# Storing four blocks of F and forming the inner sums at their use; accumulating writes to y_out; W_down cast in DRAM

**Profile.** The page is one execution under the profiler, slowest core; times in us unless marked ns, Lnnn a source line. Parts: engine busy times, 40 slices in busy tenths (PEclk is TensorE's granted clock), DMA queues, the critical chain, the costliest instruction groups (busy, mean ns, idle before and its releaser), DMA issues.

```text
span 2867.7 us, 35645 instructions; the slowest of 8 cores (2825.4 to 2867.7 us)
## 1 busy us (share of the span) xinstructions
PE 2770.2 (97%) x12976; PEld 1259.5 (44%) x12976; DVE 1523.6 (53%) x1767; ACT 695.5 (24%) x810; POOL 109.2 (4%) x209
## 2 busy tenths in 40 slices
PE   5999999998999999999999999998999989999898
PEld 3544444443444444444444444443444434444344
DVE  3332456665665666666666666651223435434575
ACT  3343233333333333333333333310000100000000
POOL 1000000000000000000000000000000000000000
PEclk8999999999999999999999999999999999999999
DMA  9642158567787765657475646679956786678895
GB/s 205 191 152 84 56 115 187 172 177 195 190 187 194 179 201 132 198 167 187 138 199 160 199 137 194 176 238 302 290 158 218 269 289 243 221 273 262 284 339 193
DMA packets 281547, 570.29 MB, mean 199 GB/s; under 512 B 17664, under 2 KB 196128, under 8 KB 253600
## 3 DMA queue, kind: packets, MB, share of 16 engines
q1 hardware_dynamic: 223632, 358.14, 43.6%
q0 software_dynamic: 29520, 151.14, 17.4%
q10 hardware_dynamic: 28224, 58.73, 6.2%
HBM read 341.29 MB, written 205.82 MB: 191 GB/s over the span
## 4 chain that ended last, share of the span: by engine, by line
PE 84%; DMA 9%; DVE 4%; issue 2%; SPq 1%; ACT 1%; DVEq 0%; POOL 0%; ACTq 0%; POOLq 0%
PE ps L368 48%; PE ps L445 10%; PE ps L452 10%; PE ps L304 9%; PE ps L399 5%; DMA y_out<-ot 3%; DMA xt<-x_full 2%; DMA wraw<-wd 1%; DMA t_scr<-wt 1%; DMA f_scr<-FB 1%; PE ps L290 1%; SPq L1102 1%; DMA ys_scr<-xs 1%; PE ps L279 0%; DVE FB L859 0%
## 5 line engine op out<-in xcount | busy, mean ns | idle before, releaser
L368 PE MATMUL ps<-T,wop 128*128 128x512 f16 x2048 | 459.3, 383 | 21.0 <-ACT sA L544 21.0
L368 PE MATMUL ps<-X,wr 128*128 128x512 f16 x2048 | 452.7, 379 | 0.0
L368 PE MATMUL ps<-X,wop 128*128 128x512 f16 x2048 | 452.5, 379 | 0.0
L445 PE MATMUL ps<-Wb,F 128*128 128x512 f16 x1568 | 350.9, 382 | 21.6 <-DVE vB L947 17.3
L452 PE MATMUL ps<-Wb,F 128*128 128x512 f16 x1568 | 348.4, 381 | 0.0
L368 PEld LDWEIGHTS ps<-T,wop 128*128 128x128 f16 x2048 | 201.4, 99 | 269.3 <-issue 33.1
L368 PEld LDWEIGHTS ps<-X,wop 128*128 128x128 f16 x2048 | 200.4, 98 | 241.6
L368 PEld LDWEIGHTS ps<-X,wr 128*128 128x128 f16 x2048 | 200.3, 98 | 241.8 <-issue 0.7
L445 PEld LDWEIGHTS ps<-Wb,F 128*128 128x128 f16 x1568 | 153.5, 98 | 210.2 <-issue 28.2
L399 PE MATMUL ps<-wo,ysT 128*128 128x512 bf16 x1024 | 225.4, 384 | 15.2 <-DVE ot L871 15.2
L452 PEld LDWEIGHTS ps<-Wb,F 128*128 128x128 f16 x1568 | 154.1, 98 | 187.0 <-issue 3.8
(11 more groups left out here) (108 smaller groups left out, 2225.2 us busy)
## 6 DMA issues: line engine op xcount, KB each, us to landing
F<-f_scr SPq DMA_DIRECT2D x98, 1024.0 KB, 6.9
wr<-wgu POOLq DMA_DIRECT2D x64, 1024.0 KB, 7.8
f_scr<-FB SPq DMA_DIRECT2D x64, 896.0 KB, 9.0
f_scr<-SO SPq DMA_DIRECT2D x48, 896.0 KB, 11.3
t_scr<-wt SPq DMA_DIRECT2D x64, 512.0 KB, 9.2
Wb<-t_scr POOLq DMA_DIRECT2D x16, 2048.0 KB, 12.6
Wb<-wd POOLq DMA_DIRECT2D x12, 2048.0 KB, 12.0
xb<-x_full SPq DMA_DIRECT2D x18, 1024.0 KB, 7.7
```

Of the source, the lines that this page charges most:

```text
L368: inst = TE.matmul(bank(2 * pb + h), lhs[:, kt, :], rhs[:, kt, h * 512:(h + 1) * 512], start=bool(first) and kt == 0, stop=(kt == 7), skip ...
L445: inst = TE.matmul(bank(base + t), F_b[2 * p % 4][:, kt, t * P:(t + 1) * P], W[:, kt, :], start=fresh and kt == 0, stop=False, skip_group_ ...
```

**Old kernel.**

| what | value |
|---|---|
| time, median of 3 runs | 2870.22 us (2868.99 to 2876.65) |
| profiled execution, span of the slowest core (core 0) | 2867.7 us |
| spans of the 8 cores in it | 2825.4 to 2867.7 us |
| TensorE busy, share of the span | 2770.2 us, 97% |
| VectorE busy | 1523.6 us, 53% |
| ScalarE busy | 695.5 us, 24% |
| moved by DMA, mean rate | 570.29 MB, 199 GB/s |
| f_scr stores in the gate stage | 64 + 48 of 896 KB |
| F loads in down | 98 of 1024 KB, 6.9 us each |
| W loads in down | 28 of 2048 KB, 12.0 to 12.6 us each |

**Task.**

```python
xn = layernorm(x)
xp = xn @ W_in.T;  dt = softplus(xp @ W_dt.T + b_dt);  a = exp(-dt * exp(log_A))
ys = associative_scan(a, xp)                # along time
attn = ys @ W_out.T
F = silu((xn @ w_gate) * s_gate) * ((xn @ w_up) * s_up)     # int8 weights, 8192 wide
out = x + attn + (F @ w_down) * s_down                      # w_down int8
```

**Patch.**

- f_scr holds, for each of the seven outer combinations, the four blocks of F instead of seven inner operands. One store of 14 slices follows every second pass g; the outer sums over inner operands go, and the seven outer combinations are made by `dve_fsum` on the four blocks. In down, `dve_fops` makes the inner sums in place, four operations on 128 x 8192 f16 elements in each outer block, in five F buffers of 2 MB.
- The W_out stage stores x plus its product to y_out. Down adds scaled tiles to y_out by accumulating DMAs of GpSimd's queue, from seven `ot` buffers. With one accumulator instead of two, the outer block qi = 3 writes each of its 16 tiles to two places: 96 writes in all, where there were 64, and no reads of r_scr.
- The three combinations of W_down that were cast at load are cast from DRAM to DRAM in passes 11 to 58 (48 DMAs), and W is then loaded by the queue of ScalarE, the first four blocks by SyncE's queue in the W_out stage. The casts of W_out move from passes 10 to 25, one in each, to passes 3 to 10, two in each. The scratch memory for GpSimd's DMA is halved.

```diff
 ORD_Q = (0, 1, 5, 6, 3, 4, 2)
-ORD_R = (0, 1, 5, 6, 4, 3, 2)
-OUT_Q = {1: (0, 0), 4: (1, 0), 5: (1, 1), 6: (0, 1)}
+DEST = {1: ((0, 0),), 3: ((1, 0), (1, 1)), 4: ((1, 0),), 5: ((1, 1),), 6: ((0, 1),)}
 BLK = {1: (0, 0), 4: (1, 1), 5: (1, 0), 6: (0, 1)}
 BO = (0, 1, 2, 3, 6, 7, 4, 5)
+OUTS = [(qi, k, t, d) for qi in range(7) if qi in DEST for k in (1, 4, 5, 6) for t in range(4)
+        for d in DEST[qi]]
+O_AT = {x: o for o, x in enumerate(OUTS)}
...
+def f_slots(qi):
+
+    b = [0, 1, 2, 3, 4]
+    for _ in range(qi):
+        b = [b[0], b[2], b[4], b[3], b[1]]
+    return b
...
-    nc = bass.Bass("TRN2", target_bir_lowering=False)
+    nc = bass.Bass("TRN2", target_bir_lowering=False, dynamic_dma_scratch_size=8192)
...
+    w_scr = nc.dram_tensor("w_scr", [3, 4, P, 16, QW], F16, kind="Internal").ap()
+    f_scr = nc.dram_tensor("f_scr", [7, 2, 2, P, 16, QW], F16, kind="Internal").ap()
     t_scr = nc.dram_tensor("t_scr", [4, 4, P, 16, QW], F16, kind="Internal").ap()
-    r_scr = nc.dram_tensor("r_scr", [TR, DM], F32, kind="Internal").ap()
...
-    FB = [at(f"FB{i}", 155648 + 14336 * i, [P, 2, 7, QW], F16) for i in range(2)]
-    SO = [at(f"SO{i}", 184320 + 7168 * i, [P, 7, QW], F16) for i in range(2)]
+    FP = [at(f"FP{i}", 155648 + 14336 * i, [P, 7, 2, QW], F16) for i in range(2)]
...
                 W = Wb[b[(0, 1, 0, 2, 0, 1, 3)[k]]]
+                F = F_b[f[(0, 1, 0, 2, 4, 3, 1)[k]]]
...
                     TE.wait_ge(s_wl[b[0]], 16 * (qi + 1))
+                    TE.wait_ge(s_F[f[0]], 16 * f_loads(qi, f[0]))
                 elif k == 1:
                     TE.wait_ge(s_wl[b[1]], 16 * (qi + 1))
+                    TE.wait_ge(s_F[f[1]], 16 * f_loads(qi, f[1]))
...
                     TE.wait_ge(s_wv, 4 * qi + 2)
+                    TE.wait_ge(s_fv, 4 * qi + 3)
                 elif k == 4:
                     TE.wait_ge(s_wv, 4 * qi + 4)
+                elif k == 6:
+                    TE.wait_ge(s_fv, 4 * qi + 4)
...
-                    for kt in range(8):
-                        inst = TE.matmul(bank(base + t), F_b[2 * p % 4][:, kt, t * P:(t + 1) * P],
-                                         W[:, kt, :], start=fresh and kt == 0, stop=False,
-                                         skip_group_check=not fresh)
-                inst.then_inc(s_dh, 1)
-                TE.wait_ge(s_F[(2 * p + 1) % 4], 16 * ((2 * p + 1) // 4 + 1))
-                for t in range(4):
-                    for kt in range(8):
-                        inst = TE.matmul(bank(base + t), F_b[(2 * p + 1) % 4][:, kt, t * P:(t + 1) * P],
-                                         W[:, 8 + kt, :], start=False, stop=(kt == 7),
+                    for kt in range(16):
+                        inst = TE.matmul(bank(base + t), F[:, kt, t * P:(t + 1) * P], W[:, kt, :],
+                                         start=fresh and kt == 0, stop=(kt == 15),
                                          skip_group_check=not fresh)
...
-            AC.dma_start(out=r_scr[tt * P:(tt + 1) * P, q * QW:(q + 1) * QW],
-                         in_=ot[n % 4][:, :]).then_inc(s_ot[n % 4], 16)
+            AC.dma_start(out=y_out[tt * P:(tt + 1) * P, q * QW:(q + 1) * QW],
+                         in_=ow[n % NWO][:, :]).then_inc(s_ot[n % NWO], 16)
...
+    def act_W(qi, role):
+        slot = w_slots(qi)[role]
+        inner = (0, 2, 1, 3)[role]
+        if qi:
+            AC.wait_ge(s_d, 28 * (qi - 1) + (16, 20, 24, 28)[role])
+            if role == 0:
+                AC.wait_ge(s_wv, 4 * (qi - 1) + 4)
+        m = ORD_Q[qi]
+        src = w_scr[m] if m < 3 else t_scr[(3, 0, 1, 2)[m - 3]]
+        AC.dma_start(out=Wb[slot][:, :, :].rearrange("p k c -> p (k c)"),
+                     in_=src[inner].rearrange("p k c -> p (k c)")).then_inc(s_wl[slot], 16)
...
+                if qi < 6 and k >= 3:
+                    act_W(qi + 1, k - 3)
...
+    def dve_fsum(i):
+        fp = FP[i % 2]
         VE.wait_ge(s_f, 4 * i + 4)
-        vchain(VE.tensor_add(out=fb[:, :, 4, :], in0=fb[:, :, 6, :], in1=fb[:, :, 3, :]))
-        VE.tensor_sub(out=fb[:, :, 6, :], in0=fb[:, :, 0, :], in1=fb[:, :, 6, :])
-        vchain(VE.tensor_sub(out=fb[:, :, 5, :], in0=fb[:, :, 4, :], in1=fb[:, :, 0, :]))
-        VE.tensor_sub(out=fb[:, :, 2, :], in0=fb[:, :, 1, :], in1=fb[:, :, 5, :]).then_inc(s_fin, 1)
-
...
-        VE.wait_ge(s_fin, 2 * n + 2)
-        VE.wait_ge(s_f0, 32 * n + 16)
-        VE.tensor_sub(out=FB[0][:, 0], in0=FB[0][:, 0], in1=FB[0][:, 1]).then_inc(s_fo, 1)
-        if n:
-            VE.wait_ge(s_so[0], 32 * n)
-            VE.wait_ge(s_so[1], 16 * n)
-        VE.tensor_add(out=SO[0][:, :, :], in0=FB[0][:, 1], in1=FB[1][:, 1]).then_inc(s_fo, 1)
-        VE.wait_ge(s_fo, 4 * n + 1)
...
+        VE.tensor_sub(out=fp[:, 2], in0=fp[:, 1], in1=fp[:, 5]).then_inc(s_fin, 1)
...
-            if g and g % 4 == 0:
-                dve_outer123(g // 4 - 1)
-            if g > 1 and g % 4 == 1:
-                dve_outer4(g // 4 - 1)
...
+    def dve_fops(qi, which):
+        f = f_slots(qi)
+        a, b, c, d, e = (F_b[i] for i in f)
+        if which == 0:
+            VE.wait_ge(s_F[f[2]], 16 * f_loads(qi, f[2]))
+            VE.wait_ge(s_F[f[3]], 16 * f_loads(qi, f[3]))
+            if qi:
+                VE.wait_ge(s_d, 28 * qi)
+            else:
+                VE.wait_ge(s_r, 64)
+                for i in range(2):
+                    VE.wait_ge(s_ot[i], 16 * len(range(i, 64, NWO)))
+            VE.tensor_add(out=e[:, :, :], in0=c[:, :, :], in1=d[:, :, :]).then_inc(s_fv, 1)
+        elif which == 1:
+            VE.wait_ge(s_F[f[0]], 16 * f_loads(qi, f[0]))
+            VE.wait_ge(s_fv, 4 * qi + 1)
+            VE.tensor_sub(out=c[:, :, :], in0=a[:, :, :], in1=c[:, :, :]).then_inc(s_fv, 1)
+        elif which == 2:
+            VE.wait_ge(s_d, 28 * qi + 4)
+            VE.wait_ge(s_fv, 4 * qi + 2)
+            VE.tensor_sub(out=a[:, :, :], in0=e[:, :, :], in1=a[:, :, :]).then_inc(s_fv, 1)
+        else:
+            VE.wait_ge(s_d, 28 * qi + 8)
+            VE.wait_ge(s_fv, 4 * qi + 3)
+            VE.tensor_sub(out=b[:, :, :], in0=b[:, :, :], in1=a[:, :, :]).then_inc(s_fv, 1)
+
+    def dve_buf(qi, k, t, d):
+
+        o = O_AT[(qi, k, t, d)]
+        if o >= NOT:
+            VE.wait_ge(s_oy[o % NOT], 16 * (o // NOT))
+        elif o >= 4:
+            VE.wait_ge(s_ot[o - 2], 16 * len(range(o - 2, 64, NWO)))
+        return ot[o % NOT][:, :]
+
+    def dve_emit(qi, k, t, src, free):
+
+        ti, ni = BLK[k]
+        aa = acc[:, ti, ni, t, :]
+        bufs = [dve_buf(qi, k, t, d) for d in DEST[qi]]
+        sd = [sdb[:, N0 * 1024 + ni * QW:N0 * 1024 + ni * QW + QW] for _, N0 in DEST[qi]]
+        if qi in (4, 5):
+            if qi == 5:
+                VE.tensor_add(out=aa, in0=aa, in1=src)
+            vchain(VE.tensor_mul(out=bufs[0], in0=src, in1=sd[0]))
+            VE.engine_nop().then_inc(free, 1)
+            VE.engine_nop().then_inc(s_o, 1)
+            return
+        vchain(VE.tensor_add(out=bufs[-1], in0=aa, in1=src))
+        VE.engine_nop().then_inc(free, 1)
+        if qi == 3:
+            VE.tensor_mul(out=bufs[0], in0=bufs[1], in1=sd[0]).then_inc(s_o, 1)
+        VE.tensor_mul(out=bufs[-1], in0=bufs[-1], in1=sd[-1]).then_inc(s_o, 1)
...
         else:
-            if qi == 5:
-                VE.tensor_add(out=aa, in0=aa, in1=v)
-            vchain(VE.tensor_add(out=buf, in0=ab if qi in (4, 5) else aa, in1=v))
-            VE.engine_nop().then_inc(s_us, 1)
-            dve_out(o)
+            dve_emit(qi, k, t, v, s_us)
 
     def dve_down():
         for qi in range(7):
             for k in range(7):
-                if k in (0, 1, 2, 3):
-                    dve_wops(qi, k)
+                if k == 0:
+                    dve_fops(qi, 0)
+                    dve_fops(qi, 1)
+                    dve_wops(qi, 0)
                 if qi == 0 and k == 0:
                     VE.wait_ge(s_sd, 16)
                     vchain(VE.tensor_scalar(out=sdb[:, :], in0=sdb[:, :], scalar1=isc[:, 0:1],
                                             scalar2=None, op0=ALU.mult))
-                if k in (1, 4, 5, 6) and not (qi == 0 and k == 6):
+                if k == 1:
+                    dve_wops(qi, 1)
+                    dve_fops(qi, 2)
+                elif k == 2:
+                    dve_wops(qi, 2)
+                    dve_fops(qi, 3)
+                elif k == 3:
+                    dve_wops(qi, 3)
+                if qi == 0 and k == 6:
+                    VE.wait_ge(s_q0c, 4)
+                    VE.engine_nop().then_inc(s_rd, 4)
+                elif k in (1, 4, 5, 6):
                     for t in range(4):
                         dve_tile(qi, k, t)
-                elif qi == 0 and k == 6:
-                    VE.wait_ge(s_q0c, 4)
-                    VE.engine_nop().then_inc(s_rd, 4)
+
 
     def dve_prog():
...
+    def pool_wd(i):
+        x, inner, e = i // 16, i // 4 % 4, i % 4
```

(248 more changed lines are left out.)

36 lines of the change are left out of this document (1 added, 35 removed).

**Predicted.** TensorE was taken to bound the kernel, so only its idle time could move: 8 + 10 + 5 = 23 us off about 2870 gives 2847, set at 2853 us because other cores have fewer stalls; range 2826 to 2892.

**After the run.** Slower: a run takes 5.4% more time than it did.

The changed kernel takes 3027.89 us (median of 4 runs, 3026.02 to 3029.91) against 2870.22 (median of 3 runs, 2868.99 to 2876.65) for the kernel before: a ratio of 1.054, with a 95% interval from 1.0524 to 1.0557. The profiled execution took 3026.34 us; its slowest core is core 6, with a span of 3024.8 us, the others lie between 2914.3 and 2978.1.

What follows compares the result with a forecast made beforehand.

Steps and rivals of the forecast that it cites:

- 8 of 16 us of stall back: Gate stage, core 0, 500 to 1000 us: 8 of TensorE's 16 us idle come back, despite one larger store.
- 10 us were expected back: Start of W_out: 10 of 15 us of TensorE idle come back, with W loads and most last F stores removed.
- 24 us of new stalls: Down: new stall from added F operations and late W in the blocks, plus doubled writes, 24 us together.
- 29 of waits on the old stores: Down after its first block, core 0: 29 us of TensorE idle, taken as waits on the old y_out stores.
- about 5 us less: Down: net gain of 5 us, as new stalls eat up most of the old waits.
- put at 7 us: Down, first block: 7 us of new stall, as its last F block is loaded only after W_out.
- put at 5 us: Down, fourth block: its doubled writes cost 5 us.
- the strongest way to a slower kernel: Down, fourth block: 24 accumulating writes through 7 buffers, 27 us of stall; slower by over 0.3% given chance 0.27.
- 20 us for each write: Down, fourth block, slower case: at 20 us each, 24 accumulating writes need 69 us against 41.5 us.
- put at 2 us each: Down, the blocks counted beside the first and the doubled writes: 2 us of new stall each, from F operations and late W.

Runs made afterwards that it cites:

- the mended kernel: Changed kernel with the F store behind the W_down slice and gate-stage casts as before the change (W_down casts left out): ratio 1.0222 to the kernel before.

**Why the prediction was wrong.**

It said 2853 us, in a range from 2826 to 2892, and faster as the likeliest outcome; the kernel takes 3027.9, 5.4% more than before (interval 5.24 to 5.57%).

**The step that failed is the gate stage.** In each pass of that stage VectorE needs a new 256 KB slice of W_down, which SyncE's queue loads. The prediction saw that one larger store of F now stands ahead of the slice in every second pass, and still expected 8 of 16 us of stall back, because VectorE's outer sums go. The stage became 130 us longer on the slowest core instead (1576.8 to 1706.6 us), and this is the main cause of the measured outcome. The store of 1792 KB, issued first, holds up the slice behind it in the same queue: the slice took up to 35.5 us to land, VectorE waited 199 us for slices in all (21 before), and TensorE waited 126 us for the copy that follows (21 before). With the store put behind the slice and nothing else changed, VectorE waits for no slice on the core that was read and the stage of the slowest core falls to 1608 us; with the casts of weights put back as they were as well, to 1578.5, the level of the kernel before. About 98 us of the 130 are thus undone by the order alone, and about 30 more by taking the cast traffic away too; the kernel before with that cast traffic alone also grows by 26 us, and its gate stage by 30 (one execution). The Trainium skill, in "DMA: Bandwidth & Descriptors", section "Two DMAs through the same engine are not ordered", says that the descriptors of one queue of a DMA engine start in order. The trace agrees: the same slice takes up to 35.5 us behind the store and at most 22.2 ahead of it.

**The larger store is not larger in what stands ahead of the slice.** The kernel before also had 1792 KB there, as two stores of 896 KB, but only once in four passes. What made the waits long is, by the times at which they fall, that the casts of W_out run beside it. Of the 126 us on core 6, 91 lie in five waits between 433 and 727 us, while those casts are issued two in a pass (447.9 to 700.2 us); behind 1000 us, where the store still stands ahead of the slice in every second pass and casts of W_down run, 17 us are left. In the kernel before with the cast traffic added, where 1792 KB stand ahead once in four passes, three waits of together 45 us fall beside the same casts. No run moved the casts of W_out alone, so their part is argued from the times and not shown.

What hid the step was that VectorE was taken as the thing to be relieved. It had time to spare: its busy time between 500 and 1000 us was 320 us of 500 before. What it lacked was its input. Even with store and casts put right, where it hardly waits for slices any more, the stage only comes back to its old length: there TensorE waits 22.9 us for another copy of ScalarE, behind a late load of the scan's input, in place of 21.0 for the first. So the removed sums bought nothing that shows. The warning was in the chain of waits before, where the long waits of this stretch end with the load of the slice (13.5 us at 757 us), two stores of F issued just ahead of it.

**The cast traffic was not priced.** Two casts of W_out a pass in passes 3 to 10 and 48 casts of W_down after them had no term in the sum. Together they cost about 30 us.

**At W_out** 10 us were expected back; the stage of the slowest core went from 240.2 to 238.7 us, 1.5 in place of 10. The first tiles of x still land late there (42 us in the chain of waits at 2045 us).

**In down** 24 us of new stalls were set against 29 of waits on the old stores, so about 5 us less. The 29 were misread: they are all the time of that stretch in which TensorE was not busy, some 7 us behind its last product among them; its waits were 21.6. Down became 24 us longer on the slowest core (712.0 to 736.4), and 40 us of TensorE's waits remain in it. The parts went unevenly. The first of the seven outer blocks, put at 7 us, waits 4.9. The fourth, which writes each of its tiles to two places, was put at 5 us and shows 27.1 us of waits with the start of the block behind it (17.6 + 9.5). That is the 27 us which the prediction gave as the strongest way to a slower kernel, and writes that come back late through seven buffers are indeed behind it. That the sizes meet is partly luck: the prediction took 20 us for each write, while the median on this core is 8.6 us and single ones take 33. With the second write of that block left out, the longest down of the cores shrinks by 16 us. The block after it, with single writes, has another wait of 8.2 behind it; the other blocks, put at 2 us each, wait nothing. Before, writes of 35 and 37 us stood in the chain of waits as well, and VectorE waited 54 us for writes in down, where it now waits 64. But then only two of VectorE's operations on W stood between its late tiles and the third product of the next block; now three of the sums of F, formed in place, stand there too. With three of the four sums of a block cut to a sixteenth, two of them among these, in the kernel whose gate stage is mended, the longest down falls by 44 us, from 770.8 to 727.2. Even that kernel, which leaves most of the sums out, takes 0.6% more than the kernel before.

**What stays open.** When the gate stage is mended, down grows by 33 us on the slowest core (736 to 770 us), so that the mended kernel is still 2.2% slower than the kernel before (interval 1.5 to 2.9%). The cores then enter down within 33 us of each other, with the changed kernel within 99 us (last W_out products), which would fit with more of them loading the memory at once. Against this as the whole cause stands the run with the casts alone put back: its cores were 131 us apart, and down still took up to 753.6 us. A run that shifts the cores against each other was not made. Nor was it tried whether plain writes to y_out would land sooner than accumulating ones: before, plain writes took up to 38.0 us, and accumulating ones now take up to 44.1, so the length says little against accumulating. The halved scratch memory of GpSimd's DMA and the loads of W by ScalarE's queue were not tried apart either; the mended kernel keeps both.

**What to carry to other kernels.**

Before a store is moved or issued more often, look at what stands behind it in the same queue, how long the engine that needs that can wait, and what other traffic runs in the same passes; here it paid to issue the small load with a deadline ahead of the bulk. Then look at the next load behind the bulk, which takes over a part of the delay. Time saved on an engine counts only if the chain of waits passes through its work and not through its input. And an operation put just behind a variable wait is not free on an engine with time to spare: it takes the slack that used to swallow the wait.

**What the runs showed of the hardware that was not expected.**

A 256 KB load that needed 3.9 us at best, with the store behind it, took 35.5 us behind 1792 KB and 512 KB of stores in its queue, while casts of W_out were issued from another queue. With the order turned, a 192 KB load that needed 3.0 us at best took 30.1 us, issued 12.7 us after the store. A 256 KB write to y_out took 33.2 us while loads of 2048 KB from two other queues were under way. The Trainium skill, in "DMA: Bandwidth & Descriptors", section "Issuing engines are not separate DMA queues", says that transfers run on the same 16 DMA engines and interleave, whichever engine started them; the trace agrees: the write's own queue did not keep its 33.2 us short.

TensorE's granted clock was 0.90 between 500 and 1000 us on core 6 after, where 82% of the stretch was busy, against 0.99 before with 97%. The group of products in which these waits fall took 470.9 us in all over the gate stage against 459.3, so some 12 us of the loss are clock and not waiting.
